# Unused products on TensorE in the emptying of one pipeline and the filling of the next

## The chip, the cores and the metric

The kernel runs on one core of a Trainium2 chip. The metric is the device time of one execution in microseconds. The engines are TensorE (PE in the profile, its weight loads PEld), VectorE (DVE), ScalarE (ACT), GpSimd (POOL) and SyncE (SP, which issues DMAs).

## The reference, cut to what matters

The input x is 4 batches of 512 tokens of width 128. Four layers come one after the other, each added to x:

```python
x = x + _L0_xattn_ref(_layernorm(x), ctx, ...)      # cross attention, 16 heads, 77 context rows
x = x + _L0_ffn_ref(_layernorm(x), ...)             # quantised feed-forward: 128 -> 512 -> 128, gelu
x = x + _L1_xattn_ref(_layernorm(x), ctx, ctx)      # softmax(x ctx^T / sqrt(128)) ctx, one head
x = x + _L1_ffn_ref(_layernorm(x), ...)             # six layers of local attention and gated feed-forward
```

The last of them holds nearly all of the time. Each of its six layers projects q, k and v (128 to 3 x 1024), normalises and rotates q and k, attends in windows of 32 tokens, projects back, and runs a gated feed-forward of width 341. Nothing in the reference corresponds to the products that the change adds: their results are read by nobody.

## The kernel before, in words

The program has two blocks, one after the other, and each engine has its own instruction stream in each of them.

**First block** (`first_layers`). It computes the first three layers and hands normalised, transposed tokens to the second block. The 16 tiles of 128 tokens are taken as 8 units of two tiles. All engines run a software pipeline: `all_units` (L264) goes through steps 0 to 15, and in each step calls `work(run)`, where `run(behind, job, ...)` does the job for the unit that started `behind` steps ago, if there is such a unit. So steps 0 to 8 fill the pipeline, and from step 10 on ever fewer jobs are left. PE's order within a step is the list in `work` (L919): names with c are the first attention, with t the quantised feed-forward, with x the second attention, with l the hand-over. In steps 10 to 15 the jobs that are left on PE are those with `behind` of 3 or more:

- `c_output` (L857), 3 behind: ten products for the output of a tile
- `t_turn_x` and two `t_first_layer` (L869, one 128x512 bf16 product each), 4 behind
- two `t_turn_h` (L875: four transposes of the hidden layer that POOL has quantised at L360 and L362) and one `t_second_layer` (L882), 5 behind; the other `t_second_layer` and `x_turn_x` (transposes, L815), 6 behind
- `x_score` (L895), `x_turn_probs` (L903) and `x_output` (L910), 7 behind; `l_turn` (L815), 8 behind

Between the x jobs lie copies and exponentials on ACT and maxima and updates on DVE, and POOL normalises (L341) and quantises. PE writes its results to PSUM. The first attention's scores use banks 0 to 3; all else goes through a ring of banks 4 to 6, and bank 7 holds small values. DVE takes the last scores out in its step 9 (`c_shift`, semaphore `c_shifted`).

**Second block** (`local_layers`). Work is cut into 48 halves: 6 layers, 4 batches, 2 halves of 256 tokens. `all_halves` (L1107) runs a pipeline five steps deep over them. The first 8 steps are written out, the five later layers are a hardware loop, and the last steps are written out again. In a half, PE makes for each of two tiles four projections for q and k (`project` with j from 0 to 3, L1643) and two for v (j of 4 and 5). ACT squares each q/k projection (L1474) and copies it (L1480), DVE sums the squares (L1277), ACT takes roots, DVE scales (L1306), and POOL rotates a tile in six operations (L1225, L1227, L1232, L1233). PE transposes the result (L1651), makes scores (L1671) into banks 0 and 1, and weighs the values (L1707) into banks 2 and 3, first in step 2. Projections and transposes go through a ring of banks 4 to 6. Ahead of the loop PE waits for the constants that DVE sets up (`set_done`), and makes two 128x512 bf16 products (L1852) that open the score banks.

Of the kernel before, what the change touches and what calls it, by code (L numbers as in the profile page):

```python
# [17 lines left out]
TILES = B * NT  # L18
# [30 lines left out]
UNITS = TILES // 2  # L49
# [34 lines left out]
def first_layers(nc, x_sb, ident, w, a):  # L84
# [18 lines left out]
    with ExitStack() as ctx:  # L103
        def sb(name, shape, dt=F32):
            return ctx.enter_context(nc.sbuf_tensor(name, shape, dt))

        def sem(name):
            return ctx.enter_context(nc.semaphore("f_" + name))

        ps = ctx.enter_context(nc.psum_tensor("ps_f", [P, 8, BANK], F32))  # L110

        def ring(*product):
# [39 lines left out]
        w1T = sb("w1T", [P, H], BF16)  # L152
# [4 lines left out]
        ident_bf = sb("ident_bf", [P, P], BF16)  # L157
# [31 lines left out]
        c_normed, c_turned_x, c_xT, c_scores, c_mx, c_shifted = (  # L189
            sem(n) for n in ("c_normed", "c_turned_x", "c_xT", "c_scores", "c_mx", "c_shifted"))  # L190
# [73 lines left out]
        def all_units(work):  # L264

            for step in range(UNITS + DEEP - 1):
                def run(behind, job, *args):
                    if 0 <= step - behind < UNITS:
                        job(step - behind, *args)
                work(run)  # L270

        block = ctx.enter_context(nc.Block())
# [41 lines left out]
        def _(pool):  # L314
# [49 lines left out]
            def work(run):  # L364
# [15 lines left out]
                run(5, t_quantise_hidden, 1)  # L380

            all_units(work)

        @block.vector
        def _(dve):
# [171 lines left out]
            def work(run):  # L557
# [24 lines left out]
                run(1, c_shift, 0, 1)  # L582

            all_units(work)
            dve.wait_ge(x_done, TILES)
            dve.wait_ge(w.got_c, 16 * N_CONST)
# [3 lines left out]
        def _(act):  # L590
# [142 lines left out]

            act.wait_ge(rows_set, 5)
            all_units(work)

        @block.tensor
        def _(pe):
# [204 lines left out]
                run(6, x_turn_x)  # L943
                run(8, l_turn)

            all_units(work)


def local_layers(nc, x_sb, ident, shared, a, out):
# [7 lines left out]
    with ExitStack() as ctx:  # L957
        def sb(name, shape, dt=F32):
            return ctx.enter_context(nc.sbuf_tensor(name, shape, dt))

        def sem(name):
            return ctx.enter_context(nc.semaphore("l_" + name))

        ps = ctx.enter_context(nc.psum_tensor("ps_l", [P, 8, BANK], F32))


        PB_S, PB_O, PB_R, PB_Z = 0, 2, 4, 7
# [12 lines left out]
        def ring(*product):  # L980
            return ps[:, PB_R + RING.index(product) % BANKS, :]
# [24 lines left out]
        wmask = sb("wmask", [P, 2, 2 * QUAD, 64], BF16)  # L1006
        ident_bf = sb("ident_bf_l", [P, P], BF16)
# [17 lines left out]
        set_done = sem("set_done")  # L1025
# [24 lines left out]
        SET = 4 + 4 * QUAD + 3  # L1050
# [3 lines left out]
        def half(l, b, u):  # L1054

            return 2 * (B * l + b) + u
# [36 lines left out]
        def ring_free(eng, h, *product):  # L1093


            k = RING.index(product)
            bank, step = k % BANKS, h + BEHIND[k]
            while not isinstance(step, int) or step >= 0:
                k -= 1
                if k < 0:  # L1100
                    k, step = k + len(RING), step - 1
                half = step - BEHIND[k]
                if k % BANKS == bank and (not isinstance(half, int) or 0 <= half < HALVES):
                    wait_taken_out(eng, half, *RING[k])
                    return
# [15 lines left out]
        def at_half(halves):  # L1121

            def run(behind, job, *args):
                if halves[behind] is not None:
                    job(*halves[behind], *args)
            return run

        @block.sync
        def _(sp):
# [62 lines left out]
            for g, (n0, k, _) in enumerate(OUT):  # L1192
                sp.wait_ge(f_done, g + 1)
                sp.dma_start(out.rearrange("b (i p) d -> p (b i) d", p=P)[:, n0:n0 + k, :], x_sb[:, n0:n0 + k, :]).then_inc(stored, 16)
# [437 lines left out]
        def _(pe):  # L1632
            def project(l, b, u, t, j):

                h = half(l, b, u)
                if j in (0, 4):
                    pe.wait_ge(x_new, 2 * h + 2)
                    pe.wait_ge(got_qkv[0], 16 * (l // 2) + 16)
                    pe.wait_ge(got_qkv[1], 16 * ((l + 1) // 2) + 1)
                ring_free(pe, h, "project", t, j)  # L1640
                w = wqkv[:, ds(l % 2, 1), j * BANK:(j + 1) * BANK].rearrange("p o n -> p (o n)")
                c0 = u * HALF + t * P
                pe.matmul(ring("project", t, j), xT[:, b, c0:c0 + P], w,  # L1643
                          start=True, stop=True).then_inc(proj_made if j < 4 else values_projected[t], 1)

            def turn_qk(l, b, u, t, g):
                T = 2 * half(l, b, u) + t
                pe.wait_ge(rotated, T + 1)
                ring_free(pe, half(l, b, u), "qk", t, g)
                for c in range(4):  # L1650
                    last = pe.transpose(ring("qk", t, g)[:, c * P:(c + 1) * P], rot[:, t, (4 * g + c) * P:(4 * g + c + 1) * P], ident[:, :])  # L1651
                last.then_inc(qk_turned, 1)
# [151 lines left out]
            def work(halves):  # L1804
                run = at_half(halves)
                run(2, project, 1, 5)
                run(2, score, 0, 1)
                run(0, project, 0, 0)
                run(4, turn_xn)
                run(1, turn_qk, 0, 0)  # L1810
                run(3, weigh, 2)
                run(3, turn_p, 3)
                run(4, gates_0_1)
                run(2, project, 0, 4)
                run(4, gate_2_value_0)
                run(2, project, 0, 5)
                run(4, values_1_2)
                run(1, turn_qk, 0, 1)
                run(0, project, 0, 1)
                run(0, project, 0, 2)  # L1820
                run(0, project, 0, 3)
                run(1, turn_qk, 0, 2)
                run(3, weigh, 3)
                run(4, second_layer)
                run(3, turn_o, 2)
                run(2, score, 1, 0)
                run(2, turn_p, 0)
                run(0, project, 1, 0)
                run(1, turn_qk, 0, 3)
                run(2, score, 1, 1)  # L1830
                run(1, turn_qk, 1, 0)
                run(0, project, 1, 1)
                run(3, turn_o, 3)
                run(2, turn_p, 1)
                run(2, weigh, 0)
                run(1, turn_qk, 1, 1)
                run(0, project, 1, 2)
                run(0, project, 1, 3)
                run(3, project_out)
                run(2, turn_o, 0)  # L1840
                run(1, turn_qk, 1, 2)
                run(2, weigh, 1)
                run(1, turn_qk, 1, 3)
                run(1, project, 1, 4)
                run(3, turn_mid)
                run(2, turn_o, 1)
                run(1, score, 0, 0)
                run(2, turn_p, 2)
# [67 lines left out]
```

## Time and profile before

| | us |
|---|---|
| median of 3 runs | 1992.64 |
| lowest and highest run | 1990.68, 1995.74 |
| the profiled execution | 1989.04 |
| its span, first to last instruction | 1987.2 |

The profiled execution's mean granted TensorE clock was 0.956 of full speed. Busy shares of the span: PE 92%, ACT 79%, POOL 77%, DVE 71%. Read it so: the span is cut into stages with different limits, the first block up to about 260 us, a filling stage up to about 400 us, and a steady stage behind it; the busy shares are means over all of them, so a stage is judged from its own rows.

### The profile page before, as it was taken

The page shows a single profiled execution, that of the slowest core. Times are in us where ns is not written, and L with a number is a line of the kernel's source. Part 1 is how long each engine was busy: PE and PEld are TensorE (multiplying, and loading weights), DVE is VectorE, ACT ScalarE, POOL GpSimd, SP SyncE. Part 2 cuts the span into 40 slices and gives each one's busy share as a digit, 9 for nine tenths or more (in the row PEclk, how much of TensorE's full clock was granted, in tenths as well). Part 3 has the DMA queues.
Part 4 walks back from the last instruction along what each step waited for, and adds up shares of the span by engine and source line. Part 5 has one row for each costly group of instructions (what it writes and reads, how often), then busy time and mean ns, then how long its engine had stood idle before and what let it go on. Part 6 is the DMA issues. An engine that isn't in the chain of part 4 may idle for free. (4 is left out here: it accounts for less than half of the span.)

```text
span 1987.2 us, 81407 instructions
## 1 busy us (share of the span) xinstructions
PE 1836.0 (92%) x31832; PEld 1280.8 (64%) x31832; DVE 1404.8 (71%) x3018; ACT 1568.8 (79%) x3117; POOL 1525.2 (77%) x795
## 2 busy tenths in 40 slices
PE   7898646899999999899998999998999989999996
PEld 5566423567676766677675767666776757767765
DVE  3488534577777777677776777776777767777763
ACT  5467657988888888788887888887888878888863
POOL 2388758878888887888787888878888878888840
PEclk8899667999999999999999999999999999999997
DMA  3600000010103010012101121110121001110110
GB/s 96 176 1 1 1 21 20 24 43 21 44 25 95 23 44 25 22 43 78 43 22 39 30 81 36 32 37 22 43 77 43 22 25 43 32 54 25 43 38 27
DMA packets 50263, 80.43 MB, mean 40 GB/s; under 512 B 13211, under 2 KB 35533, under 8 KB 49101
## 3 DMA queue, kind: packets, MB, share of 16 engines
q1 hardware_dynamic: 49181, 73.95, 13.3%
q8 instruction: 269, 4.41, 0.9%
q14 instruction: 125, 1.02, 0.2%
q10 hardware_dynamic: 528, 1.05, 0.2%
q0 software_dynamic: 160, 0.00, 0.0%
HBM read 23.48 MB, written 3.57 MB: 14 GB/s over the span
## 5 line engine op out<-in xcount | busy, mean ns | idle before, releaser
L1225 POOL TENSOR_TENSOR rot<-raw,tab 128x1024 f32<-128x1024 f32 x192 | 453.1, 2360 | 255.0 <-DVE raw L1306 218.2
L1643 PE MATMUL ps_l<-wqkv,xT 128*128 (+1 forms) x1152 | 592.5, 617 | 35.9 <-issue 15.7
L1227 POOL TENSOR_TENSOR raw<-raw,tab 128x1024 f32<-128x1024 f32 x192 | 453.4, 2361 | 15.1
L1277 DVE TENSOR_REDUCE ps_l<-sq 128x8 f32<-128x512 f32 x384 | 263.1, 691 | 110.3 <-ACT sq L1474 110.2
L1474 ACT ACTIVATE sq<-ps_l 128x512 f32<-128x512 f32 x384 | 230.4, 601 | 70.0 <-PE ps_l L1643 66.1
L1643 PEld LDWEIGHTS ps_l<-wqkv,xT 128*128 128x128 f32 x1152 | 194.6, 195 | 136.7 <-issue 83.8
L1651 PE MATMUL ps_l<-ident,rot 128*128 128x128 f32 x1536 | 241.8, 281 | 21.0 <-POOL rot L1233 14.3
L1651 PEld LDWEIGHTS ps_l<-ident,rot 128*128 128x128 f32 x1536 | 178.5, 142 | 99.9 <-issue 50.5
L1232 POOL TENSOR_TENSOR rot<-rot,raw 128x1024 f32<-128x1024 f32 x96 | 226.4, 2359 | 7.5
L1306 DVE TENSOR_TENSOR raw<-raw,ps_l 128x1024 f32<-128x1024 f32 x192 | 229.6, 1217 | 3.4
L1480 ACT ACTIVATE raw<-ps_l 128x512 f32<-128x512 f32 x384 | 226.0, 602 | 6.1 <-POOL rot L1233 6.1
L1233 POOL TENSOR_TENSOR rot<-rot,raw 128x1024 f32<-128x1024 f32 x96 | 227.1, 2366 | 0.0
L1671 PEld LDWEIGHTS ps_l<-kT_l,qT 64*32 64x32 f32 x12288 | 137.2, 107 | 81.0 <-issue 80.9
L1671 PE MATMUL ps_l<-kT_l,qT 64*32 64x64 f32 x12288 | 172.8, 227 | 12.3 <-issue 9.5
L1732 PE MATMUL ps_l<-oT,lwo 128*128 128x256 f32 x768 | 175.3, 382 | 1.5 <-ACT qT L1514 0.8
L1540 ACT ACTIVATE oT<-ps_l 128x512 f32<-128x512 f32 x192 | 115.1, 599 | 75.8 <-PE ps_l L1723 74.3
L1732 PEld LDWEIGHTS ps_l<-oT,lwo 128*128 128x128 f32 x768 | 146.7, 191 | 41.3 <-issue 22.6
L1707 PE MATMUL ps_l<-v_l,prT_l 64*32 64x65 f32 x6144 | 166.5, 225 | 0.0
L1707 PE MATMUL ps_l<-vs,prT_l 64*32 64x65 f32 x6144 | 161.9, 226 | 0.0
L1323 DVE TENSOR_REDUCE mx_l<-ps_l 128x8 f32<-128x512 f32 x192 | 131.5, 685 | 42.2 <-PE ps_l L1671 40.3
L1707 PEld LDWEIGHTS ps_l<-v_l,prT_l 64*32 64x32 f32 x6144 | 134.9, 106 | 33.0 <-issue 33.0
L1774 PE MATMUL ps_l<-xc,lw 128*128 128x256 f32 (+1 forms) x576 | 152.5, 390 | 0.9 <-ACT xc L1557 0.9
(228 smaller groups left out, 3509.6 us busy)
## 6 DMA issues: line engine op xcount, KB each, us to landing
vs<-v_l SPq DMA_DIRECT2D x48, 390.0 KB, 3.9
vs<-v_l SPq DMA_DIRECT2D x120, 130.0 KB, 3.6
vs<-v_l SPq DMA_DIRECT2D x48, 260.0 KB, 4.0
wqkv<-in_wqkv SPq DMA_DIRECT2D x6, 1536.0 KB, 7.4
lwo<-in_lwo SPq DMA_DIRECT2D x48, 64.0 KB
vw_flat<-vw_rows SPq DMA_DIRECT2D x4, 616.0 KB
vw<-vw_flat SPq DMA_DIRECT2D x4, 576.0 KB, 4.2
lw<-in_w SPq DMA_DIRECT2D x6, 341.0 KB
```

The lines of the kernel that those rows point to most:

```text
L1225: pool.tensor_tensor(w, r, tab[:, u, 2 * k, t:t + 1, :].broadcast_to([P, HEADS, DH]), ALU.mult).then_inc(rot_step, 1)
L1227: pool.tensor_tensor(r, r, tab[:, u, 2 * k + 1, t:t + 1, :].broadcast_to([P, HEADS, DH]), ALU.mult).then_inc(rot_step, 1)
L1232: pool.tensor_tensor(w[:, :, 0, :], w[:, :, 0, :], r[:, :, 1, :], ALU.add)
L1233: pool.tensor_tensor(w[:, :, 1, :], w[:, :, 1, :], r[:, :, 0, :], ALU.add).then_inc(rotated, 1)
L1277: dve.tensor_reduce(n2[:, t, 8 * j:8 * j + 8], sq[:, i % NSQ, :].rearrange("p (h d) -> p h d", d=DH), X_AXIS, ALU.add).then_inc(n2_done, 1)
L1306: dve.tensor_tensor(r, r, inverse, ALU.mult).then_inc(scaled, 1)
L1474: act.activation(sq[:, i % NSQ, :], ring("project", t, j), ACT.Square).then_inc(sq_ready, 1)
L1643: pe.matmul(ring("project", t, j), xT[:, b, c0:c0 + P], w, start=True, stop=True).then_inc(proj_made if j < 4 else values_projected[t], 1)
L1651: last = pe.transpose(ring("qk", t, g)[:, c * P:(c + 1) * P], rot[:, t, (4 * g + c) * P:(4 * g + c + 1) * P], ident[:, :])
L1671: last = pe.matmul(ps[WIN * g:WIN * g + WIN, PB_S + par, c:c + 64], qT[rows, u, 4 * g2 + j, WIN * w:WIN * w + WIN], kT[rows, u, 4 * g2 + j ...
L1707: last = pe.matmul(ps[WIN * g:WIN * g + WIN, PB_O + xy, j * DV:(j + 1) * DV], prT[rows, s % 2, j, WIN * g:WIN * g + WIN], places[xy][g][ro ...
L1732: last = pe.matmul(ring("project_out")[:, 0:HALF], wo[:, c, :], oT[:, c, :], start=(c == 0), stop=(c == PAIRS - 1))
```

## The change

It has two parts. In the first block, each PE job of steps 10 to 15 is followed by two products of the bf16 identity with the transposed first weights, 128x512, written to bank 0, where no scores are left. Ahead of the two stands a wait until all 32 halves of scores have been taken out. In the second block, each of the q/k projections of the first two halves is followed by one product of the identity with the bf16 mask, 128x512, written to bank 2, which is first used for weighed values in step 2. Ahead of it stands a wait for the constants.

```diff
@@ all_units
                 def run(behind, job, *args):
                     if 0 <= step - behind < UNITS:
                         job(step - behind, *args)
+                        return step - behind
                 work(run)
@@ first_layers, PE
-            all_units(work)
+            def keep_busy(units):
+
+                pe.wait_ge(c_shifted, 2 * TILES)
+                for _ in range(2):
+                    pe.matmul(ps[:, 0, :], ident_bf[:, :], w1T[:, :], start=True, stop=True)
+
+            def work_and_fill(run):
+                def run_and_fill(behind, job, *args):
+                    unit = run(behind, job, *args)
+                    if unit is not None and unit + behind > UNITS + 1:
+                        keep_busy(unit)
+                work(run_and_fill)
+
+            all_units(work_and_fill)
@@ local_layers, PE, project
                 pe.matmul(ring("project", t, j), xT[:, b, c0:c0 + P], w,
                           start=True, stop=True).then_inc(proj_made if j < 4 else values_projected[t], 1)
+                if isinstance(h, int) and h < 2 and j < 4:
+                    pe.wait_ge(set_done, SET)
+                    pe.matmul(ps[:, PB_O, :], ident_bf[:, :], wmask[:, 0, :, :].rearrange("p w j -> p (w j)"), start=True, stop=True)
```

## Rows read from the trace of the kernel before

**Rows 1.** The page: the span, PE's share, and the granted clock in 40 slices.

```profile
span 1987.2 us, 81407 instructions
...
PE 1836.0 (92%) x31832; PEld 1280.8 (64%) x31832; DVE 1404.8 (71%) x3018; ACT 1568.8 (79%) x3117; POOL 1525.2 (77%) x795
...
PEclk8899667999999999999999999999999999999997
```

**Rows 2.** Busy time by stretch: from:to, length, busy by engine, clock, DMA share, GB/s.

```profile
203.40:212.40 9.00, 5.10 (x42) 4.38 (x40) 6.56 (x33) 5.44 (x17) 8.36 (x10) 0.99 0.01 2
...
217.30:230.20 12.90, 8.05 (x37) 5.96 (x36) 7.36 (x32) 7.59 (x20) 10.60 (x13) 0.50 0.00 1
...
240.80:247.60 6.80, 4.19 (x19) 3.33 (x18) 3.32 (x17) 3.09 (x12) 3.13 (x4) 0.50 0.00 0
...
265.00:270.30 5.30, 5.30 (x8) 2.36 (x7) 1.05 (x2) 4.43 (x6) 0.00 (x0) 0.50 0.45 130
```

**Rows 3.** All waits of POOL from 203 to 229 us: total, times, longest.

```profile
POOL ln_x_t L346 <- DVE inv L507: 0.6, 2, 0.3
```

**Rows 4.** In order of time, between emptying steps 11 and 12: start, duration, instruction.

```profile
226.59 1.11 PE L875 MATMUL ps_f<-ident,hid_f 128*128 128x128 f32 x4 [1.18 <-POOL hid_f L362]
...
227.74 0.60 ACT L683 ACTIVATE hqT<-ps_f 128x512 bf16<-128x512 f32 x1 [2.70 <-PE ps_f L875]
...
229.00 1.28 ACT L677 ACT_TABLE_LOAD   x1
...
232.28 0.69 POOL L360 TENSOR_SCALAR hid_f<-hid_f,h_inv 128x512 f32<-128x512 f32 x1 [0.51 <-DVE h_inv L529]
```

**Rows 5.** PE in order of time, from step 12 to the block's end.

```profile
240.27 0.69 PE L815 MATMUL ps_f<-ident,ln_x_x 128*128 128x128 f32 x2
...
241.61 1.08 PE L895 MATMUL ps_f<-ctxT_scaled,xnT_x 128*128 128x77 f32 x4
243.94 0.68 PE L903 MATMUL ps_f<-ident,pr_x 128*77 128x128 f32 x2 [1.26 <-ACT pr_x L694]
245.19 1.19 PE L910 MATMUL ps_f<-ctx_sb,prT_x 77*128 77x128 f32 x4 [0.56 <-ACT prT_x L700]
247.17 0.66 PE L815 MATMUL ps_f<-ident,ln_x_x 128*128 128x128 f32 x2 [0.79 <-DVE x_sb L554]
...
249.05 1.10 PE L895 MATMUL ps_f<-ctxT_scaled,xnT_x 128*128 128x77 f32 x4 [0.79 <-ACT xnT_x L688]
...
258.21 0.69 PE L815 MATMUL ps_f<-ident,ln_x_l 128*128 128x128 f32 x2 [3.94 <-POOL ln_x_l L341]
```

**Rows 6.** The same kinds of PE work before 212.4 us, at the high clock.

```profile
200.33 0.38 PE L869 MATMUL ps_f<-w1T,xqT 128*128 128x512 bf16 x1
...
203.91 0.64 PE L895 MATMUL ps_f<-ctxT_scaled,xnT_x 128*128 128x77 f32 x4
...
206.88 0.38 PE L903 MATMUL ps_f<-ident,pr_x 128*77 128x128 f32 x2
...
209.09 0.66 PE L875 MATMUL ps_f<-ident,hid_f 128*128 128x128 f32 x4 [1.82 <-POOL hid_f L362]
...
209.80 0.61 PE L910 MATMUL ps_f<-ctx_sb,prT_x 77*128 77x128 f32 x4
```

**Rows 7.** In order of time, the local pipeline's filling on PE, ACT and POOL.

```profile
264.83 1.03 PE L1852 MATMUL ps_l<-wmask,ident_bf_l 128*128 128x512 bf16 x2 [5.92 <-DVE wmask L1266]
...
265.65 5.93 PE L1643 MATMUL ps_l<-wqkv,xT 128*128 128x512 f32 x8
...
271.73 0.60 ACT L1474 ACTIVATE sq<-ps_l 128x512 f32<-128x512 f32 x1
...
278.20 2.35 POOL L1225 TENSOR_TENSOR rot<-raw,tab 128x1024 f32<-128x1024 f32 x1 [14.81 <-DVE raw L1306]
...
311.57 3.44 PE L1643 MATMUL ps_l<-wqkv,xT 128*128 128x512 f32 x4
...
322.54 2.35 POOL L1225 TENSOR_TENSOR rot<-raw,tab 128x1024 f32<-128x1024 f32 x1 [1.83 <-DVE raw L1306]
```

## The prediction

> **What bounds the kernel now.** I read the page first, then the table of stretches, the waits, and the instructions in order of time. The page says that PE is busy for 92% of the span and that its clock is high in nearly all slices; the low digits stand in slices 5 to 7, about 200 to 350 us [rows 1]. That is where the first block empties and the local pipeline fills, and the change edits nothing else. The table of stretches shows what happens there: until 212.4 us the clock is 0.99 of full speed (2.4 GHz) with PE busy 5.10 of 9.0 us; behind that it is 0.50 (1.2 GHz) with PE busy 8.05 of 12.9 us in the second emptying step and 4.19 of 6.8 us in a late one, and it stays so until PE has worked without a pause from 265.0 to 270.3 us [rows 2]. So the clock is lost where PE is lightly used, and a slow PE costs time only where it stands on the path. Over the first two emptying steps it does not: POOL waits 0.6 us in all from 203 to 229 us [rows 3].
>
> **How many products, and the price of one.** The emptying steps are numbers 10 to 15 of PE's order, from 203.4 to 258.9 us. They hold 13, 12, 9, 6, 4 and 1 jobs, 45 together, each now followed by two products of 512 columns in bf16: 90. The local part adds 16, one behind each of the eight q/k projections in both of the first two halves. A 128x512 bf16 product alone took 0.38 us at the high clock [rows 6], and two together 1.03 us at the low one [rows 7]. 512 columns at 2.4 and 1.2 GHz are 0.21 and 0.43 us, which fits both rows with 0.17 us for the way through. So two products occupy PE for 0.43 us at the high clock and 0.86 at the low one. Should a weight load of the identity not lie beside other work, each would cost up to 0.1 us more; I take 0, since such loads run beside matmuls in most of the trace, and keep +0.4 us over the products on the path for the range. The waits that come with the products (the last scores shifted, the constants set) are met: the turned probabilities that PE handles in step 9 need the same scores, and PE waits for the constants once ahead of the local loop. What is queued behind each product is only PE's next job. No queue of SP or POOL is passed, no DMA moves.
>
> **Is the high clock held?** A step 11 of 12.9 us leaves PE 4.85 us idle even at the low clock [rows 2]. Its 12 jobs bring 24 products, 5.1 us at the high clock; with some 5 us of own work at that clock PE is then busy about 10 of 12.9 us, well above the 5.10 of 9.0 at which the clock was lost. I take it as held through step 14.
>
> **First block, along the path at the high clock.** Steps 10 and 11 up to 226.5 us: 0, POOL covers them (if that cover were gone, the 13 jobs of step 10 would cost 5.6 us). Then POOL's hidden layer releases four transposes on PE, which took 1.11 us [rows 4] and take 0.66 at the high clock [rows 6]: -0.45. ACT's copy, a table load, the gelus and DVE's maximum follow until POOL goes on after a wait of 0.51 us [rows 4], so the 0.45 us come through. Next, in step 12, the attention part is a chain through PE, ACT and DVE. From the start of x_turn_x to the start of x_score passed 1.34 us [rows 5], with three jobs back to back; now there are three jobs of 0.22 us and six products, 1.95 us: +0.61. This is the place where the products hurt most. The four scores go from 1.08 to 0.64 us: -0.44. The two transposes of the probabilities go from 0.68 to 0.38: -0.30; the products ahead of them fit in PE's wait of 1.26 us. The output products go from 1.19 to 0.61: -0.58; the wait ahead of them is 0.56 us and takes 0.43. Running total: -1.16 us [rows 5, 6]. The next x_turn_x waited for the update of x behind that output [rows 5], so it comes along; its one follower l_turn and four products fit before ACT has the roots done. Scores, transposes and outputs of the last pass save the same again, 0.44 + 0.30 + 0.58 = 1.32 us: -2.48 in all. PE then idles 3.94 us before the last l_turn [rows 5], where the clock may be gone again: 0 (at best -0.3). Its two products end beside ACT's last copies, before the block ends. Sum: **-2.5 us**.
>
> **Local pipeline.** PE starts behind 5.92 us of idle time [rows 7], so at the low clock, with or without the change. POOL's first rotation, at 278.20 after 14.81 us of waiting, hangs on four projections, their squares on ACT (the last at 271.73), norms and roots [rows 7]. The clock rose at the end of the unbroken stretch of 5.3 us [rows 2], when the third projection was underway; four projections took 5.93 us. Two products ahead of it at the low clock cost 0.86 us, but then more of the third projection falls under the high clock, and the third product (0.21 us) lies beside ACT's squares and copies. I get +0.5 us, with ends 0 and +1.1. From there POOL works 18 operations of 2.35 us without a pause until it waits 1.83 us at 322.54 [rows 7]; products in between are hidden but for those in the chain that ends that wait, the two projections of 3.44 us from 311.57 [rows 7]: one product between them, +0.3 (ends 0 and +0.43). Later steps have no products; the shift is carried into the stage in which PE is always busy, and to the end.
>
> **Sum.** -2.5 + 0.5 + 0.3 = **-1.7 us**. The profiled execution took 1989.04 us, 1.84 over its span, and would take 1987.3. It was 3.6 us below the median of the runs, 1992.64, which becomes 1990.9. That is 0.09%; about 0.3% (6 us) is what a measurement of this kernel can tell from no change.
>
> **Rivals.**
> *The clock falls again as the jobs thin out,* from step 12 on. For it: most of the jobs there are transposes, and PE was at 4.19 of 6.8 us and stayed low [rows 2]; even at 5.10 of 9 it fell. Against it: the products more than double PE's columns. Its time: x_turn_x to x_score then holds 3 x 0.43 + 3 x 0.86 = 3.9 us against 1.34, +2.5; minus the 0.45 of step 11; +0.7 in the next pass, where two jobs and four products (2.6 us) stand against the 1.88 us between the starts at 247.17 and 249.05 [rows 5]; +0.8 locally. Together +3.6, 1996. Chance 0.20.
> The Trainium skill, TensorE: Matmul & The Clock Gate, Part 4: PE-mode transpose, says of a transpose that "it doesn't count as PE-busy the same way". By that rule only products, scores and outputs would speak for the clock; it explains the fall at 212.4, and it leaves open whether the 0.43 us of products per job is enough. Its time would be this rival's where it is not.
>
> *The products come at the low clock all through, and PE becomes the bound.* In step 11 they then need 12 x 0.86 = 10.3 us where PE is idle for 4.85: +5.5 [rows 2]. It decides from the point where products outgrow that idle time, 0.40 us per job, which the high clock (0.43) only just passes. Steps 10 and 12 add about half as much each, the passes behind them 3: +14 with the local part, 2007. Against it: PE would be busy without a pause, and in such a stretch the clock came back [rows 2]. Chance 0.07.
>
> *The high clock is kept in the local fill too,* the product behind a projection bridging ACT's waits. The chain into POOL's wait at 322.54 could give back at most those 1.83 us, and the scores and projections behind it about 1.5; with no local loss: -2.5 - 3.3 = -5.8, 1987. Against it: one product per projection, and gaps of 5.92 and more. Chance 0.13.
>
> *The change does not do what it says:* PE's speed hardly matters in the emptying, as POOL, ACT and DVE hold other ends of it. Then 0 there and +0.8 locally, 1993.4. Chance 0.10.
>
> **Numbers.** My forecast has 0.50; its own range is 1988 to 1994, from the ends above (-3.2 to +0.6) and the spread of the runs. The range over the cases takes in the first rival and most of the third: 1986.5 to 1997. Faster by over 0.3%: half of the third rival and a little for the spread, 0.12. Slower: the second and the tail of the first, 0.09. Within: 0.79.
>
> **What would show it.** A granted clock near 1.0 from 212 to about 255 us, x_score at 0.64 us, x_output at 0.61, and the last l_turn near 255.7 instead of 258.21. PE's first local product should come near 262.3, and POOL's first rotation 2.0 us earlier than 278.20. The prediction is wrong if the clock shows 0.50 in steps 12 to 14, if POOL waits for PE before 229 us, or if the time between PE's first local product and POOL's first rotation grows by over 1.1 us.

## The result, and the profile after

The changed kernel took 1983.95 us (median of 20 runs, 1975.92 to 1989.28) beside 1990.79 us before (20 runs, 1986.87 to 1996.74): ratio 0.9963, 95% interval 0.9952 to 0.9974. That is 7.4 us faster, more than the 6 us that tell it from no change, and it lies below the predicted range of 1986.5 to 1997. The range stands on the 1992.64 us of three runs of the kernel before; over 20 runs that kernel took 1990.79, so 1.9 us of the distance to the forecast of 1990.9 lie in that start. Moved down by them, the lower end of the range would be 1984.6, and the measured time would still lie below it. The profiled execution took 1979.18 us. Measured once more on another chip (experiment e5) the ratio was 0.9974 (0.9962 to 0.9985); the mean of both is -6.3 us.

The page of the changed kernel, the lines that answer to [rows 1]:

```profile
span 1977.4 us, 81619 instructions
...
PE 1835.6 (93%) x31938; PEld 1277.5 (65%) x31938; DVE 1404.6 (71%) x3018; ACT 1568.7 (79%) x3117; POOL 1525.0 (77%) x795
...
PEclk8889978999999999999999999999999999999998
```

PE has 106 matmuls and 106 weight loads more, and slices 5 to 7 of PEclk read 978 where they read 667. The stretches that answer to [rows 2], and one more:

```profile
203.40:212.40 9.00, 7.33 (x56) 5.72 (x57) 6.30 (x31) 5.54 (x16) 8.12 (x11) 1.00 0.01 2
230.20:240.80 10.60, 7.52 (x50) 4.53 (x49) 7.42 (x31) 7.49 (x19) 7.31 (x8) 1.00 0.01 3
240.80:247.60 6.80, 5.84 (x41) 3.62 (x40) 2.56 (x13) 3.97 (x15) 3.41 (x5) 1.00 0.00 0
265.00:270.30 5.30, 5.30 (x11) 2.14 (x10) 0.96 (x2) 4.13 (x6) 0.00 (x0) 0.61 0.46 129
224.00:227.50 3.50, 2.64 (x10) 1.77 (x11) 0.00 (x0) 0.80 (x2) 3.31 (x4) 0.61 0.00 0
```

In the emptying the clock is 1.00 where it was 0.50, with PE busy 5.84 of 6.8 us instead of 4.19. One dip at 224 us is left. From 258.9 us on it is low again, so PE starts at the low clock at 265 us as before. PE in the emptying, in order of time, beside [rows 5]; L951 are the added products:

```profile
205.02 0.38 PE L816 MATMUL ps_f<-ident,ln_x_l 128*128 128x128 f32 x2
...
242.18 0.44 PE L816 MATMUL ps_f<-ident,ln_x_x 128*128 128x128 f32 x2
242.46 0.59 PE L951 MATMUL ps_f<-w1T,ident_bf 128*128 128x512 bf16 x2
...
244.19 0.56 PE L896 MATMUL ps_f<-ctxT_scaled,xnT_x 128*128 128x77 f32 x4
...
246.01 0.41 PE L904 MATMUL ps_f<-ident,pr_x 128*77 128x128 f32 x2 [0.82 <-ACT pr_x L695]
...
247.00 0.68 PE L911 MATMUL ps_f<-ctx_sb,prT_x 77*128 77x128 f32 x4
...
248.70 0.44 PE L816 MATMUL ps_f<-ident,ln_x_x 128*128 128x128 f32 x2 [0.59 <-POOL ln_x_x L342]
...
258.27 0.44 PE L816 MATMUL ps_f<-ident,ln_x_l 128*128 128x128 f32 x2 [3.28 <-POOL ln_x_l L342]
```

And the l_turn of step 9 in the kernel before, from which the emptying is counted:

```profile
203.18 0.38 PE L815 MATMUL ps_f<-ident,ln_x_l 128*128 128x128 f32 x2
```

From that l_turn to the last one passed 258.27 - 205.02 = 53.25 us, and 258.21 - 203.18 = 55.03 before: -1.78 us. POOL's first rotation came at 278.02, 19.75 us behind the last l_turn, against 19.99. So the spot that the change edits is 2 us shorter, while the whole span is 9.8 us shorter. (The changed profile even entered the emptying 1.84 us later.) The rest comes later, in code that the change does not touch: 2.9 us in the filling just behind, of which half is given back, 1.4 and 4.1 us in the two stages of the table below, and 2.6 us from POOL's last operation of that table to the end (84.2 us, 86.8 before). Where this comes from was the question of the experiments.

### The profile page after: what moved, and what is told of

Read it like the earlier page. It is cut to its first block and busy times, and to the rows that moved or that the text cites. A ratio compares the mean times of both kernels' runs of the same rounds, so it can differ in the third digit from the quotient of the medians.

```text
span 1977.4 us, 81619 instructions
## 1 busy us (share of the span) xinstructions
PE 1835.6 (93%) x31938; PEld 1277.5 (65%) x31938; DVE 1404.6 (71%) x3018; ACT 1568.7 (79%) x3117; POOL 1525.0 (77%) x795
## 5 line engine op out<-in xcount | busy, mean ns | idle before, releaser
L1239 POOL TENSOR_TENSOR rot<-raw,tab 128x1024 f32<-128x1024 f32 x192 | 453.0, 2360 | 248.2 <-DVE raw L1320 220.0
L1668 PEld LDWEIGHTS ps_l<-ident,rot 128*128 128x128 f32 x1536 | 177.0, 142 | 94.2 <-issue 46.5
```

Source lines behind the costliest of these rows:

```text
L1239: pool.tensor_tensor(w, r, tab[:, u, 2 * k, t:t + 1, :].broadcast_to([P, HEADS, DH]), ALU.mult).then_inc(rot_step, 1)
```

## The experiments

The texts below call each POOL operation of L1225 in the kernel before (L1239, L1242 or L1228 in others) a "tile", in order from 0 to 191. There are two of them to a real tile of 128 tokens and four to a half, so "tiles 16 to 32" is the time from the start of operation 16 to that of operation 32, four halves, about 412 to 548 us; these steps are still written out. "Tile 32 to the last" goes to operation 191 and holds the hardware loop. In neither is an added product near. No experiment leaves out work of the reference. "Length" is the number of instructions by which PE's stream grew before the local loop, matmuls and weight loads counted (the waits ride on matmuls); an f32 product counts four. Each ratio is to the kernel before on the same chip, with its interval in the table.

**e1 and e2: one part each.** e1 has no local products, e2 no `work_and_fill`.

```diff
# e1
-                if isinstance(h, int) and h < 2 and j < 4:
-                    pe.wait_ge(set_done, SET)
-                    pe.matmul(ps[:, PB_O, :], ident_bf[:, :], wmask...)
# e2
-            all_units(work_and_fill)
+            all_units(work)
```

> Only the 90 products of the emptying, none in the local part. Clock theory: the granted clock stays near 1.0 from 212 to 255 us and the emptying is 1.8 to 2.5 us shorter; if that is all the emptying gives, the ratio to before is 0.9988 (-2.5 us). Rival, the products of the local part are a loss (+0.8 us as predicted): this kernel is faster than the change, about 0.996. Rival, code layout: most of the gain of 7 us is here too, since most of the added instructions are, 0.997.

> Only the 16 products behind the projections of the first two halves. Clock theory: they bring the return of the high clock nearer and bridge some of PE's pauses in the filling, worth 2 to 5 us: ratio 0.9975 to 0.999, with 10 us less at the low clock between 265 and 360 us. As predicted before: +0.8 us, ratio 1.0004. Code layout: 48 more instructions, about the same as before, 1.000.

1.0013 (interval 1.0000 to 1.0026) and 1.0027: the local part alone is slower than before, the emptying alone at best equal, and together they are 0.9963. None of the expectations named this. e1's emptying was 53.35 us, so its 1.7 us were there and were more than lost elsewhere. Two parts that add up so badly pointed to a third cause, which both carry.

**e3: the same instructions without array work. e4: more array work.**

```diff
# e3
-                    pe.matmul(ps[:, 0, :], ident_bf[:, :], w1T[:, :], start=True, stop=True)
+                    pe.matmul(ps[:, 0, 0:8], ident_bf[:, :], w1T[:, 0:8], start=True, stop=True)
# the local product likewise; e4, in the change:
+                    for _ in range(2):
                         pe.matmul(ps[:, PB_O, :], ident_bf[:, :], wmask...)
```

> Both parts, each product with 8 columns in place of 512: the same instructions, waits and weight loads, hardly any array work. Clock theory: the clock falls at about 212 us as before and the gain is gone, ratio 0.9995 to 1.0005. Code layout or instruction supply: the gain stays, 0.9963. If the weight loads count for the clock, the clock stays high and the emptying gains more than with wide products, about 4 us, ratio 0.998 or lower.

> As the change, with two products behind each projection of the first two halves in place of one (32 in all). Clock theory with pauses as the cause of each fall: a longer bridge, fewer us at the low clock between 270 and 330 us, 1 to 3 us faster than the change, ratio 0.995. If what counts is delay on PE's path: 1 to 2 us slower than the change, ratio 0.997.

0.9990 and 0.9993. The interval of e3, 0.9978 to 1.0002, holds both no gain and most of a small one. With narrow products the clock was low from 215 us on and the emptying took 55.35 us, so weight loads with 8 columns behind them did not keep the clock. e4 lost against the change, but its length differs too (244), which by itself I could not yet price.

**e5 to e8: both parts wide or narrow, all of one length.**

> The change itself, unaltered, beside its three relatives of the same instruction count. All theories: the ratio of the first measurement again, 0.9952 to 0.9974. If the gain belonged to one chip, it comes out near 1.000.

> The change with 8 columns in place of 512 in the local products, so the code has the same length and order. Two causes together: the emptying saves 1.8 us as in the trace of the first-block-only kernel (last l_turn 53.3 us behind that of step 9), and the code's place is worth about 2 us as in the narrow kernel: ratio 0.998. Clock alone as cause: 0.9988.

> The change with 8 columns in place of 512 in the products of the emptying. Two causes together: filling (from the first to the ninth POOL rotation pair of halves) 1.4 to 2.9 us shorter, and the code's place 2 us: ratio 0.998. Clock alone: 0.999. Code's place alone: as the narrow kernel, 0.999.

> The kernel with 8 columns in all added products once more, on the chip of the other three. Two causes together: 0.9985 to 0.9995, and the change is 3 to 5 us below it. Code's place alone: the same time as the change. Clock alone: 1.000.

0.9974 (the change), 0.9972 (only the emptying wide), 0.9985 (only the local ones wide), 0.9976 (none wide). The differences within the four are as small as their intervals; what all four share is worth more than what tells them apart. e8 was expected 3 to 5 us above the change and came out 0.4 us above it. The local products' width is worth nothing that can be measured: 0.9963 and 0.9974 against 0.9972, 0.9985 against 0.9990 and 0.9976.

**e9 to e12: length alone.** The kernel before, with small products only: 90, 128 or 16 of 8 columns in the emptying, or 53 f32 ones at the very start of PE's stream.

```diff
# in keep_busy of e9; e10 has three for the first 38 jobs, e11 one for the first 16 and none behind
+                for _ in range(2):
+                    pe.matmul(ps[:, 0, 0:8], ident_bf[:, :], w1T[:, 0:8], start=True, stop=True)
# e12, with all_units(work) as before
+            pe.wait_ge(w_sums, 1)
+            for _ in range(53):
+                pe.matmul(ps[0:8, PB_Z, 0:8], ones[:, 0:8], ones[:, 0:8], start=True, stop=True)
             pe.wait_ge(got["id"], 16)
```

> The kernel before with 90 products of 8 columns in the emptying and nothing local: the code length of the first-block-only kernel (PE's stream 180 instructions longer), without its array work. Code's place as cause: slower than before, like that kernel plus the 1.8 us that its wide products save there: ratio 1.0022, and 132.0 us from the rotation of tile 16 to that of tile 32 as there (133.8 before). Clock alone as cause of everything: 1.000 and 133.8.

> 128 products of 8 columns in the emptying, nothing local: PE's stream 256 instructions longer. If the instruction supply works in blocks of 256 instructions or a part of that, the code behind lies as in the kernel before: ratio 1.000, tiles 16 to 32 in 133.8 us. If not, anything between 0.998 and 1.003.

> 16 products of 8 columns in the emptying, nothing local: PE's stream 32 instructions longer, as in the local-only kernel. Code's place: slower than before, ratio 1.0025 to 1.003, tiles 16 to 32 in 135.1 us as there. Clock alone: 1.000 and 133.8 us.

> The kernel before with 53 small f32 products (8 rows, 8 columns; each is two loads and two matmuls) at the very start of PE's stream, 212 instructions as in the change, 1.5 ms away from where the time goes. The start itself may cost 0 to 5 us. Code's place: tiles 16 to 32 in 132.4 us and the stages behind as in the change (about 1351 us from tile 32 to the last tile, 1352.3 before), ratio 0.9985 to 1.000. Anything that needs the products in the emptying or the filling: 133.8 us and ratio 1.000 to 1.002.

1.0011, 0.9998, 1.0022, 0.9982. The last (interval 0.9968 to 0.9995) is the plainest: 212 instructions that work on nothing, in the first 4 us, while PE waits for inputs, make the kernel 0.18% faster. POOL's operations 16 and 32, of the kernel before, the change, e11, e9 and e12:

```profile
414.31 2.37 POOL L1225 TENSOR_TENSOR rot<-raw,tab 128x1024 f32<-128x1024 f32 x1 [5.12 <-DVE raw L1306]
...
548.11 2.36 POOL L1225 TENSOR_TENSOR rot<-raw,tab 128x1024 f32<-128x1024 f32 x1 [1.14 <-DVE raw L1306]
```

```profile
412.63 2.37 POOL L1239 TENSOR_TENSOR rot<-raw,tab 128x1024 f32<-128x1024 f32 x1 [5.11 <-DVE raw L1320]
...
545.05 2.36 POOL L1239 TENSOR_TENSOR rot<-raw,tab 128x1024 f32<-128x1024 f32 x1 [1.52 <-DVE raw L1320]
```

```profile
415.11 2.37 POOL L1242 TENSOR_TENSOR rot<-raw,tab 128x1024 f32<-128x1024 f32 x1 [5.12 <-DVE raw L1323]
...
550.22 2.36 POOL L1242 TENSOR_TENSOR rot<-raw,tab 128x1024 f32<-128x1024 f32 x1 [1.13 <-DVE raw L1323]
```

```profile
416.50 2.35 POOL L1239 TENSOR_TENSOR rot<-raw,tab 128x1024 f32<-128x1024 f32 x1 [5.11 <-DVE raw L1320]
...
548.58 2.37 POOL L1239 TENSOR_TENSOR rot<-raw,tab 128x1024 f32<-128x1024 f32 x1 [1.14 <-DVE raw L1320]
```

```profile
415.36 2.36 POOL L1228 TENSOR_TENSOR rot<-raw,tab 128x1024 f32<-128x1024 f32 x1 [5.12 <-DVE raw L1309]
...
547.51 2.37 POOL L1228 TENSOR_TENSOR rot<-raw,tab 128x1024 f32<-128x1024 f32 x1 [1.25 <-DVE raw L1309]
```

Subtract: 133.80, 132.42, 135.11, 132.08 and 132.15 us. The same work of the same code takes a time that goes with the length: 0.1 us or less from the expected one for e9 and e11, 0.25 us below it for e12, and 0.3 us below it for e10 (133.5).

What is lost can be seen in PE's own order. The kernel before, e10 (256 instructions longer) and e11 (32 longer):

```profile
509.54 0.81 PE L1671 MATMUL ps_l<-kT_l,qT 64*32 64x64 f32 x59
511.41 0.31 PE L1671 MATMUL ps_l<-kT_l,qT 64*32 64x64 f32 x5 [1.06 <-issue]
```

```profile
513.07 0.81 PE L1688 MATMUL ps_l<-kT_l,qT 64*32 64x64 f32 x59
514.93 0.31 PE L1688 MATMUL ps_l<-kT_l,qT 64*32 64x64 f32 x5 [1.05 <-issue]
```

```profile
511.61 0.68 PE L1688 MATMUL ps_l<-kT_l,qT 64*32 64x64 f32 x42
513.43 0.42 PE L1688 MATMUL ps_l<-kT_l,qT 64*32 64x64 f32 x22 [1.14 <-issue]
```

In the middle of a run of 64 score products, which wait for nothing between them, PE stands still for 1.06 us with no releaser but its own issue. With 256 instructions more the gap is behind the very same product, the 59th; with 32 more it is 17 products earlier, behind the 42nd; with their weight loads that is 34 instructions for the 32 added. (In e2, also 32 longer, it is 16 products earlier, behind the 43rd.) The other lengths agree: about 542 us, all eight profiles of length 212 (the change, e3, e5 to e8, e12, e13) have a pause of 0.59 to 0.87 us behind the 51st product of one run of scores, and in e4, 32 longer, it is behind the 35th of the same run. In the change the two neighbouring runs of scores go through whole:

```profile
507.45 0.86 PE L1688 MATMUL ps_l<-kT_l,qT 64*32 64x64 f32 x64
...
510.12 0.86 PE L1688 MATMUL ps_l<-kT_l,qT 64*32 64x64 f32 x64
```

Laid beside the kernel before, product by product, PE in e11 loses 1.3 us between operations 16 and 32, all of it in runs of scores; that is the whole of 135.11 against 133.80.

So PE's stream has places where issue pauses, fixed by position, and nearly all pauses over 0.5 us behind 400 us lie in runs of scores or where the hardware loop turns back. That other places cost nothing because long products or a wait cover them is argued. The turns have the longest pauses, and they too go with the length: the four took 15.4 us in all before, 18.1 in the change, 13.7 in e16. So in the loop the change loses 2.7 us at the turns; from operation 32 to the last PE is 4.9 us faster all the same, 4.2 of them in runs of scores.

That the pauses are the supply of instructions is not shown, but the traces speak for it. The page's queue for instructions (q8) moved 4.41 MB in 269 packets, 16.4 KB each, one every 7.4 us. In the three pauses above such a packet had ended 0.33, 0.30 and 0.23 us before PE stopped (at 510.03, 513.58 and 512.05 us). Over all 20 traces, 144 of the 147 pauses over 0.5 us that lie in a run of scores behind 400 us began 0.1 to 1.2 us after the end of a packet. What PE waits for then, no trace names. The Trainium skill, TensorE: Matmul & The Clock Gate, Part 2, Step-by-step: what each phase is for, speaks of a "64-byte MATMUL instruction"; by that figure a packet would be an estimated 256 instructions, which agrees with e10, where 256 more bring the pause back to the same product.

**e13 to e18: is it length alone, and how large can it get?** e13 to e16 are e1 with 8, 35, 51 or 59 small f32 products at the start; e17 and e18 are the kernel before with 64 or 104 of them.

```diff
# e13, as in e12, in the kernel of e1; the others likewise
+            for _ in range(8):
+                pe.matmul(ps[0:8, PB_Z, 0:8], ones[:, 0:8], ones[:, 0:8], start=True, stop=True)
```

> The emptying's 90 wide products, no local ones, and 8 small f32 products (32 instructions) at the start of PE's stream: 212 instructions more, as in the change. Length alone: tiles 16 to 32 in 132.4 us and the change's ratio, 0.997. If the local products matter: tiles 16 to 32 as in the first-block-only kernel (132.0), ratio 1.000.

> The same with 35 small products at the start, 320 instructions more (64 beyond 256). Length as cause: a value between 0.9965 and 1.002 that I can't tell ahead; tiles 16 to 32 at another value than 133.8, 132.4 or 135.1. Array work as cause: 0.999.

> 51 small products at the start, 384 instructions more (128 beyond 256). As the kernel of 320: by the length between 0.9965 and 1.002, by array work 0.999.

> 59 small products at the start, 416 instructions more (160 beyond 256). By the length near the first-block-only kernel of 180 (1.001) if the cost changes slowly with the place; by array work 0.999.

> 64 small f32 products at the start of PE's stream, 256 instructions, no others. Length alone, repeating every 256: ratio 0.999 to 1.001, tiles 16 to 32 in 133.8 us, tile 32 to the last in 1352 us. If instructions at the start help as such: ratio 0.998 or lower, tile 32 to the last in 1348 us.

> 104 small f32 products at the start, 416 instructions as in e16, no wide products. Length as cause with 1.8 us for the wide products: ratio 0.9965, tiles 16 to 32 in 132.1 us. If the wide products made e16's gain: 0.999 to 1.001.

All kernels, by length beyond a multiple of 256:

| length | kernel | wide in the emptying | ratio (95%) | tiles 16 to 32, us | tile 32 to the last, us |
|---|---|---|---|---|---|
| 0 | before | no | 1 | 133.8 | 1352.3 |
| 256 | e10 | no | 0.9998 (0.9987 to 1.0009) | 133.5 | 1352.3 |
| 256 | e17 | no | 1.0006 (0.9993 to 1.0018) | 134.4 | 1354.9 |
| 32 | e2, local ones wide | no | 1.0027 (1.0017 to 1.0036) | 135.1 | 1355.5 |
| 32 | e11 | no | 1.0022 (1.0009 to 1.0035) | 135.1 | 1354.9 |
| 320 = 256 + 64 | e14 | yes | 0.9962 (0.9948 to 0.9977) | 135.9 | 1348.3 |
| 384 = 256 + 128 | e15 | yes | 0.9989 (0.9977 to 1.0002) | 134.6 | 1347.4 |
| 416 = 256 + 160 | e16 | yes | 0.9956 (0.9942 to 0.9970) | 132.1 | 1346.6 |
| 416 = 256 + 160 | e18 | no | 0.9967 (0.9954 to 0.9981) | 132.6 | 1347.8 |
| 180 | e1 | yes | 1.0013 (1.0000 to 1.0026) | 132.0 | 1354.2 |
| 180 | e9 | no | 1.0011 (0.9999 to 1.0023) | 132.1 | 1355.7 |
| 212 | the change, e5 | yes | 0.9963 (0.9952 to 0.9974), 0.9974 (0.9962 to 0.9985) | 132.4, 132.4 | 1348.2, 1350.6 |
| 212 | e6 | yes | 0.9972 (0.9959 to 0.9984) | 132.5 | 1351.4 |
| 212 | e13 | yes | 0.9955 (0.9939 to 0.9971) | 132.2 | 1347.2 |
| 212 | e3, e8 | no | 0.9990 (0.9978 to 1.0002), 0.9976 (0.9964 to 0.9988) | 132.7, 132.5 | 1351.0, 1351.7 |
| 212 | e7, local ones wide | no | 0.9985 (0.9973 to 0.9998) | 132.5 | 1351.8 |
| 212 | e12 | no | 0.9982 (0.9968 to 0.9995) | 132.2 | 1348.8 |
| 244 | e4 | yes | 0.9993 (0.9981 to 1.0006) | 133.9 | 1354.3 |

Kernels of one length agree to 0.9 us in tiles 16 to 32, whatever the added instructions are and wherever they stand. From tile 32 to the last they agree less well (1347.2 to 1351.8 us at length 212), so one profile does not tell neighbouring lengths apart there. e14 has the longest time in the first of these stages and one of the shortest in all: no single stage stands for the kernel. e17 denies that small products at the start help as such. e16 was expected near e1, since their lengths differ by 20; it came out 11 us apart, so the cost jumps from place to place and can't be interpolated. e18 (0.9967 for 0.9965) fell on its expected value. e13 (0.9955) and e16 (0.9956) are the lowest ratios measured; their intervals overlap with the change's, so that they beat it is not shown.

**Size of each cause.** Length 212 without wide products in the emptying: 0.9990, 0.9976, 0.9985, 0.9982, mean 0.9983, -3.3 us (e3 and e8 are one kernel on two chips, so single ratios scatter by 0.0014). Wide against narrow products in the emptying at equal length: e1 against e9 +0.0002, e16 against e18 -0.0011, the four of 212 (mean 0.9966) against the other four -0.0017; on average -0.0009, -1.7 us. That is less than the interval of any one ratio (about 2.5 us to either side); what makes it firm are the traces, where the emptying took 52.7 to 53.4 us in all nine profiles with wide products and 54.5 to 56.0 in all eleven without (e16 53.2, e18 55.0: -1.8 us). Local width: differences of -0.7 and +0.4 us, inside the intervals. Together -5.1 us of the -6.3.

The last 1.2 us are not settled, and are inside the intervals too. The stage from tile 0 to tile 8 takes 62.5 to 63.0 us in some executions and 65.1 to 65.7 in others, even of one kernel (e3 65.39, e8 62.87), and about half of that is given back by tile 16. From 303 to 330 us the mean granted clock was 0.75 to 0.87 in all the short ones and 0.62 to 0.66 in all the long ones. With wide products in the emptying 7 of 9 profiles had the short one, without them 4 of 11 (one, e2, lay between, at 64.2); that may be a further gain of the change, or chance.

## Why the prediction was wrong, point by point

**Where the kernel loses the clock, and whether products keep it:** right but for the dip of 3.4 us. The clock stayed up with the wide products and fell with narrow ones at the same places (e3).

**Steps 10 and 11 at 0, POOL covers them:** right. POOL waited for PE nowhere before 229 us, and from the l_turn of step 9 to x_turn_x of step 12 passed 37.16 us, 37.09 before; this stretch also holds the next term.

**-0.45 for the hidden layer's transposes:** missed. The clock was at 0.61 from 224 to 227.5 us, and the first of the two groups of transposes ran in that dip. The second, which the prediction priced, did take 0.60 us for 1.11, but it began at 228.91 us, 0.52 us after POOL's operation had ended (226.46 + 1.93), where it was 0.06 us before: an output and two added products stood ahead of it (227.90 to 229.07). The time up to x_turn_x stayed the same.

**The x chain, predicted -2.03:** measured -1.85. x_turn_x to x_score took 2.01 us for the predicted 1.95, and the scores, transposes and outputs gave back what the rows at the high clock said, less 0.1. The emptying as a whole: -1.78 for -2.48.

**Local, +0.8:** the first part, predicted +0.5, is 0: from the first local product (264.63 us, 264.83 before) to POOL's first rotation passed 13.39 us, 13.37 before. The second, +0.3, can't be read beside the two lengths, 2.9 us apart, of the stage behind it.

**The step that failed:** "Later steps have no products; the shift is carried into the stage in which PE is always busy, and to the end." I priced 212 added instructions by their time on the array alone, and put what they do to the code behind them at 0 without a reason. It is not 0: the length of 212 alone was worth -3.3 us, twice the whole forecast of -1.7, and by length alone, without any wide product, measured ratios go from 0.9967 (e18) to 1.0022 (e11). No rival had this in it, and the range, made from clock and waits only, was too narrow by this cause. PE's waits on issue stood in the trace of the kernel before, and I did not ask what moves them. None of the three signs of being wrong came (the clock low in steps 12 to 14, POOL waiting for PE, the local start longer by over 1.1 us): they watched the edited stretches alone.

The rival that the clock is kept in the local fill too forecast 1987 and faster; the direction was right and the mechanism was not, since narrow local products do as well; the change's clock of 0.81 from 303 to 330 us stands in e9 and e17 too, which have no local products.

**The range:** the ends that the prediction names add up to -2.8 (-2.5 and -0.3) and -0.6 (-2.5, +0.4, +1.1 and +0.4), not to the -3.2 and +0.6 from which its own range was made. It does not alter the outcome: 1988 and 1986.5 both lie above what was measured.

## What to carry to other kernels

Where an engine with a long written-out stream bounds the kernel, an edit that adds or removes instructions ahead of its loop can move every later pause of issue, here from 7 us faster to 4 us slower; so compare an edit with a twin of the same length (the same instructions, 8 columns wide), and try a few lengths at the start of the stream before judging one. Keeping the clock with unused products was worth what the chain through PE had in it, and no more: here about 43 us fewer at the low clock (46.5 us of emptying from 212.4 us on, less the dip) gave 1.8 us.

## What the runs showed that was not expected

- A run of 64 short products can stand still for 1.06 us in its middle with no wait in it. The place repeats when the stream grows by 256 instructions, moves 16 or 17 products earlier when it grows by 32, and lies just behind the end of a 16.4 KB packet of the instruction queue.
- Where the hardware loop turns back, PE stands still for 3.2 to 4.8 us, four times in each kernel.
- Weight loads with 8-column products behind them do not keep the clock: in e3 it was at 0.50 through the emptying, as before.
- In the emptying, products that took PE from 4.19 to 5.84 busy us of 6.8 kept the clock at 1.00, though 11 of the 20 jobs from step 12 on are transposes.
- One stage takes one of two times about 2.8 us apart (with one of 20 profiles between them), in executions of one and the same kernel too; the short one goes with a higher mean clock. What decides between them stays open.
